# Six consecutive rows per partition in the norm and expert stages, and one run per partition in the slot fill

## The edit

In norm n1 and in both moe stages row p * 6 + k of a batch is now in partition p, tile k, so each partition's six rows are one run of 3072 bytes in DRAM (512 bytes before). The transposed tensors keep their order of columns: the norm stage writes them with a step of six, and f0's first transposes read the sums with a step of six. The iota that names the rows follows. A tile of 384 slots is loaded with three consecutive slots in a partition. The fill of the slots writes one run per partition, 69 or 117 rows of 516 bytes, where it wrote single rows.

```diff
@@ stage_tok, sync
-                sp.dma_start(s.rearrange("(s p) c -> p s c", p=128), empty[:, 0:n]).then_inc(filled, 16)
+                sp.dma_start(s.rearrange("(p s) c -> p s c", p=128), empty[:, 0:n]).then_inc(filled, 16)
@@ stage_norm
         def tiles(ap):
-            return ap.rearrange("(k p) c -> p k c", p=T)
+            return ap.rearrange("(p k) c -> p k c", p=T)
@@ stage_norm, scalar
-                nc.scalar.activation(split(xT[:, b % S]), halves(pb[b % 2]), ACT.Copy).then_inc(xT_ready, 1)
+                nc.scalar.activation(xT[:, b % S].rearrange("d (p a k) -> d a k p", a=2, k=3),
+                                     pb[b % 2][:, :, 0:3 * T].rearrange("d a (k p) -> d a k p", k=3), ACT.Copy).then_inc(xT_ready, 1)
@@ stage_moe, sync, load_xg
-                sp.dma_start(xg[:, i % NX], xs_s[i * P:(i + 1) * P].rearrange("(g p) c -> p g c", p=128)).then_inc(xg_loaded[i % NX], 16)
+                sp.dma_start(xg[:, i % NX], xs_s[i * P:(i + 1) * P].rearrange("(p g) c -> p g c", p=128)).then_inc(xg_loaded[i % NX], 16)
@@ stage_moe, tensor, turn_sums
-                                               sums[:, b % 2, k * T:(k + 1) * T], ident[:])
+                                               sums[:, b % 2].rearrange("d (p k) -> d k p", k=NT)[:, k], ident[:])
@@ stage_moe, gpsimd, name_rows
-                nc.gpsimd.iota(xn[:, b, :, D].bitcast(I32), pattern=[[T, NT]], base=r * B * L + b * L,
-                               channel_multiplier=1).then_inc(ids_made, 1)
+                nc.gpsimd.iota(xn[:, b, :, D].bitcast(I32), pattern=[[1, NT]], base=r * B * L + b * L,
+                               channel_multiplier=NT).then_inc(ids_made, 1)
```

## The computation

```python
h = tokenizer(x)                    # projection, depthwise conv of 3, pointwise, silu, layer norm
h = h + mamba_block(layernorm(h))   # two directions: silu(ln(0.5*(fw + bw))*g + b) + input
h = h + moe_top1(layernorm(h))      # 8 experts, 128 -> 512 -> 128, exact gelu
h = h + attention(layernorm(h))     # 8 heads of 64, rope, gated
h = h + moe_block(layernorm(h))     # moe_block(x) = x + mixed:
#   hn = ln(x) * g + b;  logits = hn @ w_r.T + b_r;  top 2 of 8 experts, softmax gates
#   mixed = gate0 * expert_i0(hn) + gate1 * expert_i1(hn)
```

## Where the time went without the edit

| what | value |
|---|---|
| median of three runs | 4149.32 us |
| the profiled execution's own time | 4137.41 us |
| span of its trace | 4135.7 us |
| granted TensorE clock, mean | 0.851 |
| busy share PE / DVE / ACT / POOL | 73% / 67% / 53% / 71% |
| DMA packets; under 2 KB | 287872; 250133 |
| tok: issue of first load to last store issued | 0.81 to 154.68 us |
| norm n1: first load issued, last DVE add of two loads | 2117.33, 2204.95 us |
| f1: first row load of the tail issued, end of span | 4034.92, 4135.7 us |
| DMA rate, window 50 to 100 us | 164 GB/s |
| DMA rate, window 2000 to 2050 us (experts of f0) | 251 GB/s |
| DMA rate, window 4050 to 4136 us | 91 GB/s |
| f0's front: SyncE issues of res loads 4, 5, 6, 7 | 1786.91, 1801.73, 1816.38, 1830.21 us |
| f1's front: wait for the first h | 10.61 us |

### One profiled run, no edit

The page is one execution under the profiler, slowest core; times in us unless marked ns, Lnnn a source line. Parts: engine busy times, 40 slices in busy tenths (PEclk is TensorE's granted clock), DMA queues, the critical chain, the costliest instruction groups (busy, mean ns, idle before and its releaser), DMA issues. The chain is left out here.

```text
span 4135.7 us, 56117 instructions
## 1 busy us (share of the span) xinstructions
PE 3008.5 (73%) x13196; PEld 2085.9 (50%) x13196; DVE 2785.9 (67%) x5666; ACT 2171.8 (53%) x4363; POOL 2926.0 (71%) x3129
## 2 busy tenths in 40 slices
PE   4288888988888888631823899999999998303880
PEld 2134444444444444331821688888888897203770
DVE  4288888888888988661731677778778786512662
ACT  3355555555555555360611677778768776502650
POOL 5389898988888988775423779779779775465550
PEclk7589999999998999855965899999999999556995
DMA  9344444443444443362632011111111110423763
GB/s 148 102 123 107 104 107 101 102 102 96 98 100 109 106 104 97 89 203 75 227 116 81 23 27 28 35 27 25 35 28 30 28 31 20 152 68 101 237 202 91
DMA packets 287872, 381.05 MB, mean 92 GB/s; under 512 B 29975, under 2 KB 250133, under 8 KB 277541
## 3 DMA queue, kind: packets, MB, share of 16 engines
q1 hardware_dynamic: 237180, 312.13, 29.8%
q10 hardware_dynamic: 32872, 43.67, 3.1%
q0 software_dynamic: 17472, 21.66, 1.7%
HBM read 269.85 MB, written 82.86 MB: 85 GB/s over the span
## 5 line engine op out<-in xcount | busy, mean ns | idle before, releaser
L879 POOL TENSOR_TENSOR mb_dbu<-mb_du,mb_bb 128x375 f32<-128x375 f32 x1024 | 942.1, 942 | 134.7 <-DVE mb_du L918 70.1
L830 ACT ACTIVATE mb_da<-mb_dt,mb_a_neg 128x375 f32<-128x375 f32 x1024 | 558.3, 569 | 339.8 <-DVE mb_hs L965 297.8
L2213 POOL TENSOR_TENSOR at_pr<-at_pr,at_gs 125x750 f32<-125x750 f32 x384 | 551.9, 1437 | 30.1
L720 PE MATMUL mb_py<-mb_hcd,mb_ident 128*128 128x375 f32 x1152 | 530.5, 547 | 29.3 <-DVE mb_hcd L957 29.1
L2119 DVE TENSOR_TENSOR at_plo<-at_pt,at_phi 125x375 fp32r<-125x375 f32 x768 | 385.2, 543 | 167.3 <-ACT at_phi L2022 155.0
L965 DVE TENSOR_TENSOR_SCAN mb_hs<-mb_da,mb_hs,mb_dbu 128x375 f32<-128x375 f32 x512 | 487.4, 983 | 13.2 <-ACT mb_da L830 9.7
L965 DVE TENSOR_TENSOR_SCAN mb_hs<-mb_da,mb_dbu 128x375 f32<-128x375 f32 x512 | 455.1, 923 | 58.3 <-ACT mb_da L830 28.2
L865 POOL TENSOR_TENSOR mb_hcp<-mb_hs,mb_cc 128x375 f32<-128x375 f32 x448 | 424.6, 948 | 88.6 <-DVE mb_hs L965 82.5
L2022 ACT ACTIVATE at_phi<-at_pt 125x375 fp32r<-125x375 f32 x768 | 331.6, 483 | 146.7 <-PE at_pt L1927 136.5
L2138 DVE TENSOR_REDUCE at_nm<-at_sc 125x1 f32<-125x750 f32 x384 | 356.5, 928 | 55.5 <-PE at_sc L1915 55.3
L957 DVE TENSOR_TENSOR mb_hcd<-mb_hs,mb_cb 128x375 f32<-128x375 f32 x576 | 301.4, 525 | 127.9 <-PE mb_cb L703 125.0
(11 more groups left out here) (238 smaller groups left out, 6187.7 us busy)
## 6 DMA issues: line engine op xcount, KB each, us to landing
mb_bb<-brow SPq DMA_DIRECT2D x128, 750.0 KB, 5.6
f_wb<-wsc SPq DMA_DIRECT2D x62, 1028.0 KB, 5.3
mb_cc<-brow SPq DMA_DIRECT2D x224, 187.5 KB, 3.3
wsc<-f_ws ACTq DMA_DIRECT2D x16, 1024.0 KB, 6.3
at_khh<-at_khh SPq DMA_DIRECT2D x64, 187.5 KB, 2.5
at_kll<-at_kll SPq DMA_DIRECT2D x64, 187.5 KB, 2.9
f_xg<-xs SPq DMA_DIRECT2D x62, 193.5 KB, 5.5
f_wf<-in_f_W ACTq DMA_DIRECT2D x32, 256.0 KB, 5.8
```

The source lines that it names most:

```text
L720: nc.tensor.matmul(py[:, c, 0:H], ident[:], (hcp if by_pool(n) else hcd)[:, x % 4], start=False, stop=(at_j % (UNITS // 2) >= UNITS // 2 - ...
L830: nc.scalar.activation(da[:, j % DA, 0:H], dt[:, d, c, k * H:(k + 1) * H], ACT.Exp, scale=a_neg[:, d, c, n:n + 1]).then_inc(da_ready, 1)
L879: nc.gpsimd.tensor_tensor(dbu[:, j % 4], du[:, d, c, k * H:(k + 1) * H], bb[:, g % 4, n % BN], ALU.mult).then_inc(dbu_ready, 1)
L2213: nc.gpsimd.tensor_tensor(pr[:, u % 3], pr[:, u % 3], gs[:, c:c + 1].to_broadcast([T, L]), ALU.mult).then_inc(scaled, 1)
```

## Expected

Transfers were taken to set the pace in four places while engines idle; mamba, attention and the PE-bound expert loops keep their time. Savings 55 + 38 + 22 + 12 + 6 - 5 = 128 us give 4021 us, range 3985 to 4062.

## Measured

New time over old: 0.9874, so faster.

The changed kernel takes 4094.77 us (median of four runs, 4087.06 to 4095.22) against 4142.75 us before; the ratio is 0.9874, 95% interval 0.9848 to 0.9901. It is 48 us faster, where 128 were forecast, and 33 us outside the range.

| stage | before, us | after, us | gained | forecast |
|---|---|---|---|---|
| tok | 163.0 | 140.8 | 22.2 | 22 |
| mamba | 1572.3 | 1572.1 | 0.2 | 0 |
| moe f0 | 382.0 | 379.5 | 2.5 | 12 |
| norm n1 | 104.7 | 91.0 | 13.7 | 38 |
| attention | 1293.5 | 1293.9 | -0.4 | 0 |

The account below looks back on a forecast made before the run.

Parts of the forecast that it names:

- The slot fill: In tok, the fill and first store of res hold the queue; 12.3 MB end near 75 us, not 99: 22 us saved.
- The tail: End of f1, from the first load of ys: load issues and landings set its 101 us; about 46 expected, 55 saved.
- Norm: Norm stage, 11.7 us a batch with DVE waiting 7.19 for loads: about 5 us saved in each of 8 batches, 38 total.
- The fronts of f0 and f1: f0's front, 14.5 us a batch with res transfers in its loop: 12 us saved; f1's 10.61 us first-load wait: 6 saved.
- The strided accesses: Steps of six in f0's transposes and in ScalarE's copy, with PE and ACT idle there: perhaps 5 us lost.
- The way to the other side: Badly spread fill runs hold the queue another 80 us and strided accesses cancel other load gains: 4175 us; slower: 0.02.

## Afterwards

### Why the prediction was right on the direction and wrong on the size

**The main cause.** The change made runs in DRAM six times longer, but its transfers over 125 partitions, norm's and the tail's among them, are carried by 5 of the 16 DMA engines, before and after: 5 or 6 packets are in flight most of the time. A run of 512 bytes takes 27 ns on an engine and one of 3072 bytes 121 ns, 19 and 25.4 GB/s, so six times the length gives a third more rate: 95 GB/s becomes 127 over five engines. The split of these transfers into 120 and 5 partitions, with nothing else touched, took norm from 91.0 to 59.7 us and the tail from 98.3 to 51.0; on the kernel before, with 512-byte runs, the same split took the whole from 4144.74 to 4065.71 us, where the change itself came to 4094.77 against 4142.75. A split into 115 and 10 left norm at 88.0 and the tail at 96.3. The DMA share goes with it: 0.35 in the tail with the change, 0.38 with 115 and 10, 0.81 with 120 and 5.

**The slot fill, forecast 22 us: the size held, the rate did not.** Tok went from 163.0 to 140.8 us. With the fill alone changed the kernel was 24.6 us below before (ratio 0.9949, interval 0.9929 to 0.997), about half of what the whole change gained. The fill runs over 128 partitions, on all 16 engines, and the larger of its two transfers landed after 30.4 us, before after 75.7; the first store behind it no longer held the queue for 30.51 us. The forecast let the fill run at 230 GB/s and end near 75 us. It ran at 404, and its large transfer, issued at 24 us, had landed before the first store was issued at 63. Sooner than that it had nothing more to give, so that 22.2 us came out as forecast in spite of the rate was in part luck.

**The tail, forecast 55 us: 2.9.** Two steps failed. The first took it that the loads of `ys` get runs of 3072 bytes. Their destination has 129 elements a row, so the runs end every 512 bytes in SBUF; with the rows laid side by side the tail went from 98.3 to 84.9 us. The second step took the rate from elsewhere: "a transfer of the same size with runs of 3000 bytes lands in 5.6 us", and 200 to 251 GB/s from the expert loop. Those transfers span 128 partitions and have 16 engines. The right rows were at hand: the tail's own DMA share was 0.36 before, at 105 GB/s, with VectorE waiting for every batch.

**Norm, forecast 38 us: 13.7.** The runs did become 3072 bytes and the issues fell from 5.01 to 0.42 us, but the same borrowed rate was used, 6 to 7.5 us a batch (1536 KB at 200 to 251 GB/s are 6.1 to 7.7). Five engines need 9.1 us for 1152 KB, and 0.9 for the transposed store that shares them; measured were 9.9 to 11.0 in the second half of the stage. The queue had been held by how slowly five engines drained it, so the shorter issue bought little: with the transfers over 125 partitions split into 120 and 5 and runs still of 512 bytes, norm's load issues took 20.6 us together, where before they took 73.7.

**The fronts of f0 and f1, forecast 12 and 6 us: 2.5 and 1.1 for the stages.** The step that failed for f0 took 1.5 us a batch in all eight batches. The period did go from 14.4 to 13.05 us, but only the last four loads of h stand in the loop, and the front, from its first load to its first scatter, went from 143.2 to 141.5 us. The stage's 2.5 us cannot be told from the 11 us by which f0 varied between kernels. With these transfers split into 120 and 5 the period was 11.05 us and the front 6.2 us shorter. f1's first wait went from 10.61 to 9.49 us, and to 7.20 with the split as well: the short runs were not its main price.

**The strided accesses, forecast 5 us lost: hardly seen on the path.** ScalarE's copy with a step of six in its destination takes 1476 ns for 796, but ScalarE waits 6 to 10 us for TensorE before all but the first, where it waits longer, and the last, which ends the stage and is 0.7 us longer. The weight loads of f0's transposes with a step of six take 312 ns, 332 before.

**The way to the other side did not come.** It feared that runs of 35 to 60 KB would spread badly. They kept 16 packets in flight, 2235 ns for 60372 bytes, 27 GB/s an engine.

By the sum: 22 held, and of the 55 + 38 + 12 + 6 = 111 us of the tail, norm and the two fronts, where transfers over 125 partitions were to get faster, 20.2 came. The direction was forecast rightly, and half of the gain came from the one term, the fill, whose transfers span 128 partitions.

### What to carry to other kernels

Before pricing a transfer from another of the same size, compare the partitions that they span: take DMA's busy share in the stage that waits for it, and if it is near a third, look for the number of engines before the length of runs. Cutting 125 partitions into 120 and 5 in two stages gained more here (79 us) than the whole change of layout (48 us, half of it from the fill), and both together gained 120 us (4025.13 against 4144.74). A run is as long as the shorter of its two sides allows: a tile with one element of padding a row undoes a contiguous layout in DRAM.

### What the runs showed of the hardware that was not expected

- A transfer over 125 or 115 partitions keeps 5 packets in flight, one over 120 about 15 and one over 128 16 (the fill with packets of 60372 bytes; 17 to 22 with packets of 516). The Trainium skill, page DMA: Bandwidth & Descriptors, section Why a DMA increments its semaphore by 16 and not by 1, gives the rule, the largest divisor up to 16 of the slowest dimension on both sides; the counts for 125, 115 and 120, and the 16 for 128, agree with it.
- Where all 16 engines carry a transfer, long runs do count: the fill went from 164 GB/s with runs of 516 bytes to 404 with runs of 35604 and 60372 bytes.
- Median time per packet: 27 ns for 512 bytes, 66 for 1548, 121 for 3072, 2235 for 60372. With the split on the kernel before, in the window of its tail with a DMA share of 0.98 and 215 GB/s, 512-byte packets took 37 ns in the mean; in the tail before, on five engines, they took 28. So short runs cost more there than on five engines. Still norm and tail came within 1.6 us of their lengths with the split and long runs: in both tails VectorE's 3.36 us are most of the 4.4 and 4.6 us between batches.
- The time that an issue holds its queue is no measure of the issue's own cost: the same bytes in the same 512-byte packets held SyncE's queue for 73.7 us in norm on five engines, and for 20.6 us in twice as many transfers with the split into 120 and 5.
- A copy from PSUM whose destination steps by 24 bytes took 1476 ns, 1.85 times the 796 ns of the plain one, while a weight load with that step took no longer.
